# Graph network stack: the last stage projects with its three weights before it mixes the nodes, the diagonal part goes to VectorE and the bias to GpSimd

## The diff under test

The normed group x3 is first turned by TensorE (cross) and copied by ScalarE. Four products, one per batch, multiply it by the second and third weights together (project), and four more by the first weight (own). ScalarE copies the two projected tiles, and TensorE sums their products with the upper and lower triangle of the adjacency, directly with the nodes on partitions, so nothing is turned back. GpSimd adds the bias, held as a row on each partition, to x3 (add_bias). VectorE adds the own product times the diagonal of the adjacency (add_own, one operation from PSUM), and the fourth sum adds the mixed tile. The order in the VectorE round becomes: fourth sum of group k-4, third norm of k-1, own addition of k-3, third sum of k, the small operations. x3 has two buffers instead of four, and its sum with the bias has four. The declarations of semaphores are left out below.

```diff
@@ -338,11 +337,12 @@
 
         kept_r = Area(sb("kept_rounded", 4 * GC + 2 * 2 * P, F32R))
         w1_r = pair(kept_r, 2 * P)
-        assert kept_r.whole.shape[1] + 14 * P <= (LANES - 1) * 4 * LC
-        kept = Area(sb("kept_scratch", 14 * P + GROUPS * 18))
+        assert kept_r.whole.shape[1] + 15 * P <= (LANES - 1) * 4 * LC
+        kept = Area(sb("kept_scratch", 15 * P + GROUPS * 18))
         raw2 = {"w1": kept.take(2 * P), "w2": kept.take(2 * P), "w3": kept.take(3 * P), "hatT": kept.take(P),
                 "adjk": kept.take(3 * P)}
         nadj, nadjT, diag = kept.take(P), kept.take(P), kept.take(P)
+        bias_rows3 = kept.take(P)
         splits2 = [("w1", w1_r)]
         bn1_stats = kept.take(GROUPS * 2 * 6)
         bn2_stats = kept.take(GROUPS * 6)
@@ -363,11 +363,12 @@
 
 
         f3 = Area(sb("late_scratch", 21 * GC))
-        mix_f = [f3.take(GB * 3 * P) for _ in range(2)]
-        z_f, oT_f = f3.take(GC), f3.take(GC)
+        proj_f = [f3.take(GB * 2 * P) for _ in range(2)]
+        z_f, x3T_f = f3.take(GC), f3.take(GC)
         y3 = [f3.take(GC) for _ in range(2)]
         y4 = [f3.take(GC) for _ in range(2)]
-        x3_f = [f3.take(GC) for _ in range(4)]
+        x3_f = [f3.take(GC) for _ in range(2)]
+        rest_f = [f3.take(GC) for _ in range(4)]
         o_f = [f3.take(GC) for _ in range(2)]
         x2_back = [f3.take(GC) for _ in range(2)]
         hid_f = [[y3[u], y4[u]] for u in range(2)]
@@ -613,7 +615,7 @@
                 sp.wait_ge(gate_sums[lane], units_of(lane) * NGATE)
             for dst, src in ((raw2["w1"], W1T), (raw2["w2"], W2T), (raw2["w3"], W3), (nadj, adj), (nadjT, adjT)):
                 sp.dma_start(dst, src).then_inc(late_weights_in, 16)
-            sp.dma_start(out_bias, bias3.unsqueeze(1)).then_inc(late_weights_in, 16)
+            sp.dma_start(bias_rows3, bias3.unsqueeze(0).broadcast_to([P, P])).then_inc(late_weights_in, 16)
             for j, v in enumerate((b1, g1, be1)):
                 sp.dma_start(bn_cols[:, 2 * j:2 * j + 2], v).then_inc(late_weights_in, 16)
             for j, v in enumerate((b2, g2, be2)):
@@ -767,11 +769,21 @@
                     nc.gpsimd.tensor_tensor(shift_cols[:, (place % 2) * GB:(place % 2) * GB + GB],
                                             mean[:, GB:2 * GB], rstd[:, GB:2 * GB], ALU.mult).then_inc(shift4, 1)
 
+            def add_bias(g, place):
+                pool.wait_ge(x3_kept, g + 1)
+                wait_if(pool, y4_made, g - 3)
+                nc.gpsimd.tensor_tensor(by_batch(rest_f[place], GB), by_batch(x3_f[place % 2], GB),
+                                        bias_rows3.unsqueeze(1).broadcast_to([P, GB, P]), ALU.add).then_inc(biased, 1)
+
             for head in range(8):
+                if head:
+                    add_bias(head - 1, (head - 1) % 4)
                 do("rstds", 0, head, head % 4)
             with pool.Fori(2, GROUPS // 4) as i:
                 for at in range(4):
+                    add_bias(i * 4 + (at - 1), (at - 1) % 4)
                     do("rstds", 0, i * 4 + at, at)
+            add_bias(GROUPS - 1, (GROUPS - 1) % 4)
             for head in range(GROUPS, GROUPS + 4):
                 do("rstds", 0, head, head % 4)
 
@@ -934,15 +946,14 @@
                     wait_if(act, z_turned, g)
                     nc.scalar.activation(z_f, xcols(g), ACT.Identity, bias=bn_work[:, 14:15],
                                          scale=bn_work[:, 10:11]).then_inc(z_scaled, 1)
-                if what == "mixed":
-                    act.wait_ge(mixed, g * GB + part + 1)
-                    wait_if(act, w3_sums, g - 1)
-                    at = part * 3 * P
-                    copy(mix_f[place % 2][:, at:at + 3 * P], banks[:, 2 + part, 0:3 * P]).then_inc(mixes_kept, 1)
-                if what == "sums":
-                    act.wait_ge(w3_sums, g + 1)
-                    wait_if(act, o_turned, g)
-                    nc.scalar.activation(oT_f, banks[:, 1, :], ACT.Identity, bias=out_bias).then_inc(w3_kept, 1)
+                if what == "crossed":
+                    act.wait_ge(x3_turned, g + 1)
+                    wait_if(act, projected, g * 3)
+                    copy(x3T_f, banks[:, 1, :]).then_inc(x3T_kept, 1)
+                if what == "projected":
+                    act.wait_ge(projected, g * 3 + part + 1)
+                    wait_if(act, mix_sums, g - 1)
+                    copy(proj_f[place % 2][:, part * GC:(part + 1) * GC], banks[:, 4 + part, :]).then_inc(proj_kept, 1)
                 if what == "norm":
                     act.wait_ge(shift4, g + 5)
                     wait_if(act, out_stored[place % 2], (g - place % 2) * 8)
@@ -954,8 +965,8 @@
                                                    bias=shift_cols[:, at:at + 1], scale=rstd[:, GB + b:GB + b + 1])
                     ins.then_inc(out_ready, 1)
 
-            late_groups(act, [("norm", 0, 6), ("sums", 0, 4), ("scaled", 0, 0), ("mixed", 0, 3), ("mixed", 1, 3), ("mixed", 2, 3),
-                              ("mixed", 3, 3)], do)
+            late_groups(act, [("norm", 0, 6), ("scaled", 0, 0), ("projected", 0, 3), ("projected", 1, 3),
+                              ("crossed", 0, 2)], do)
 
 
         @block.vector
@@ -1082,6 +1093,8 @@
                 dve.wait_ge(hat_work_done, 1)
                 nc.vector.tensor_reduce(out=hat_work[:, 0:1], in_=nadj, axis=AX.X, op=ALU.add)
                 nc.vector.tensor_reduce(out=hat_work[:, 1:2], in_=nadjT, axis=AX.X, op=ALU.add)
+                nc.vector.tensor_reduce(out=hat_work[:, 6:7], in_=raw2["adjk"][:, 0:P], axis=AX.X, op=ALU.add)\
+                  .then_inc(own_scale_made, 1)
                 nc.vector.tensor_tensor(diag, nadj, ident, ALU.mult).then_inc(hat_work_done, 1)
                 dve.wait_ge(hat_work_done, 2)
                 nc.vector.tensor_reduce(out=hat_work[:, 2:3], in_=diag, axis=AX.X, op=ALU.add)
@@ -1262,9 +1275,10 @@
 
             def add_fourth(g, place):
                 st = late_cols(place % 2)[0]
-                dve.wait_ge(o_turned, g + 1)
+                dve.wait_ge(mix_sums, g + 1)
+                dve.wait_ge(own_added, g + 1)
                 wait_if(dve, out_ready, g - 1)
-                nc.vector.tensor_tensor(y4[place % 2], banks[:, 6, :], x3_f[place], ALU.add).then_inc(y4_made, 1)
+                nc.vector.tensor_tensor(y4[place % 2], banks[:, 2, :], rest_f[place], ALU.add).then_inc(y4_made, 1)
                 dve.wait_ge(y4_made, g + 1)
                 for b in range(GB):
                     ins = nc.vector.bn_stats(st[:, GB + b, :], y4[place % 2][:, b * P:(b + 1) * P])
@@ -1273,13 +1287,21 @@
             def norm_third(g, place):
                 _, _, _, mean, _, rstd = late_cols(place % 2)
                 dve.wait_ge(late_rstd, g + 1)
-                wait_if(dve, y4_made, g - 3)
-                wait_if(dve, mixed, (g - 3) * GB)
+                wait_if(dve, x3_turned, g - 1)
+                wait_if(dve, biased, g - 1)
                 for b in range(GB):
-                    ins = nc.vector.tensor_scalar(x3_f[place][:, b * P:(b + 1) * P],
+                    ins = nc.vector.tensor_scalar(x3_f[place % 2][:, b * P:(b + 1) * P],
                                                   y3[place % 2][:, b * P:(b + 1) * P], mean[:, b:b + 1],
                                                   rstd[:, b:b + 1], ALU.subtract, ALU.mult)
                 ins.then_inc(x3_kept, 1)
+
+            def add_own(g, place):
+                dve.wait_ge(projected, g * 3 + 3)
+                dve.wait_ge(biased, g + 1)
+                nc.vector.scalar_tensor_tensor(out=rest_f[place], in0=banks[:, 3, :], scalar=hat_work[:, 6:7],
+                                               in1=rest_f[place], op0=ALU.mult, op1=ALU.add).then_inc(own_added, 1)
+
+            dve.wait_ge(own_scale_made, 1)
 
             def late_round(k, at):
 
@@ -1287,11 +1309,13 @@
                 fourth = not isinstance(k, int) or k >= 4
                 if fourth:
                     ins = add_fourth(k - 4, at)
+                if not isinstance(k, int) or 1 <= k <= GROUPS:
+                    norm_third(k - 1, (at - 1) % 4)
+                if not isinstance(k, int) or 3 <= k < GROUPS + 3:
+                    add_own(k - 3, (at - 3) % 4)
                 if third:
                     ins = add_third(k, at)
                 ins.then_inc(late_work, 1)
-                if not isinstance(k, int) or 1 <= k <= GROUPS:
-                    norm_third(k - 1, (at - 1) % 4)
                 statistics(k, third, fourth, at)
 
             for k in range(8):
@@ -1536,28 +1560,36 @@
                     for b in range(GB):
                         ins = pe.transpose(banks[:, 0, b * P:(b + 1) * P], z_f[:, b * P:(b + 1) * P], ident)
                     ins.then_inc(z_turned, 1)
-                if what == "mix":
+                if what == "cross":
                     pe.wait_ge(x3_kept, g + 1)
-                    wait_if(pe, mixes_kept, (g - 1) * GB + part + 1)
```

(49 more changed lines are left out.)

## The computation

```python
def _L3_gnn_ref(x, W, adj, bias):          # x: batch, node, feature; W: 3 x 128 x 128
    adj_0 = jnp.diag(jnp.diagonal(adj))
    adj_1 = jnp.triu(adj, k=1)
    adj_2 = jnp.tril(adj, k=-1)
    h = jnp.einsum('bjf,kfo->kbjo', x, W)
    out = (jnp.einsum('ij,bjo->bio', adj_0, h[0]) + jnp.einsum('ij,bjo->bio', adj_1, h[1])
           + jnp.einsum('ij,bjo->bio', adj_2, h[2]))
    return out + bias[None, None, :]
...
x = _layernorm(x + _L2_gnn_ref(x, adj, ...), axis=-1)
x = _layernorm(x + _L3_gnn_ref(x, W, adj, bias), axis=-1)
```

## Baseline

| | before |
|---|---|
| median of three executions | 1471.83 us |
| span of the profiled execution | 1471.6 us |
| last stage, 1260 us to the end | about 212 us, 14% |
| 1300 to 1350 us: PE busy | 50.00 of 50 us |
| 1300 to 1350 us: DVE busy | 39.44 us |
| 1300 to 1350 us: ACT busy | 39.05 us |
| 1300 to 1350 us: POOL busy | 14.91 us |
| granted TensorE clock there | 1.00 of full speed |

### One profiled run, no edit

How to read it: one execution, slowest core, us unless ns; L and a number is a source line. 1 busy time by engine, 2 the same in 40 slices (tenths; PEclk the granted TensorE clock), 3 DMA queues, 4 the chain that set the end, 5 groups by cost and what they waited for, 6 DMA issues and landing times.

```text
span 1471.6 us, 28043 instructions
## 1 busy us (share of the span) xinstructions
PE 1373.1 (93%) x9268; PEld 1095.2 (74%) x9268; DVE 1113.8 (76%) x2527; ACT 1002.0 (68%) x1923; POOL 321.4 (22%) x620
## 2 busy tenths in 40 slices
PE   5999999999999999999768999999997799799997
PEld 5889889988988898899555777777775455455553
DVE  3577877877787788778548999999998455677775
ACT  3677477657747765776337888888886466477776
POOL 0011111112111121121113343344333000122232
PEclk9899899999999999999799999999999899899999
DMA  3000100010010001001000000000000000122221
GB/s 110 1 1 3 43 1 1 15 30 1 1 30 15 1 16 30 1 1 32 1 0 8 31 22 21 29 21 21 21 29 23 22 0 0 37 87 91 89 90 51
DMA packets 19520, 37.65 MB, mean 26 GB/s; under 512 B 3312, under 2 KB 4848, under 8 KB 19312
## 3 DMA queue, kind: packets, MB, share of 16 engines
q1 hardware_dynamic: 19440, 36.60, 7.6%
HBM read 19.81 MB, written 16.78 MB: 25 GB/s over the span
## 4 chain that ended last, share of the span: by engine, by line
PE 76%; DVE 14%; ACT 6%; issue 2%; POOL 1%; DMA 0%; SPq 0%; ACTq 0%; DVEq 0%; POOLq 0%
PE banks L406 13%; PE banks L407 13%; PE banks L408 13%; PE banks L1542 6%; PE banks L1549 6%; PE banks L1460 4%; PE banks L1509 4%; ACT early_scratch L827 3%; PE banks L1440 2%; PE banks L1454 2%; DVE x_all L521 2%; PE banks L1472 2%; PE banks L1433 2%; PE banks L1436 2%; PE banks L1484 2%
## 5 line engine op out<-in xcount | busy, mean ns | idle before, releaser
L406 PE MATMUL banks<-early_rounded 128*128 128x256 f32 (+3 forms) x1424 | 456.7, 321 | 42.0 <-DVE early_rounded L1048 26.5
L407 PE MATMUL banks<-early_rounded 128*128 128x256 f32 (+3 forms) x1424 | 454.9, 319 | 0.0
L408 PE MATMUL banks<-early_rounded 128*128 128x256 f32 (+3 forms) x1424 | 454.1, 319 | 0.0
L827 ACT ACTIVATE early_scratch<-banks,consts 128x256 f32<-128x256 f32 (+2 forms) x624 | 309.4, 566 | 107.9 <-PE banks L408 100.3
L406 PEld LDWEIGHTS banks<-early_rounded 128*128 128x128 f32 x1424 | 280.8, 197 | 64.3 <-issue 26.4
L407 PEld LDWEIGHTS banks<-early_rounded 128*128 128x128 f32 x1424 | 280.6, 197 | 15.3
L408 PEld LDWEIGHTS banks<-early_rounded 128*128 128x128 f32 x1424 | 280.8, 197 | 13.9
L682 POOL CAST early_rounded<-early_scratch 128x512 fp32r<-128x512 f32 (+2 forms) x160 | 89.0, 569 | 538.5 <-DVE early_scratch L1043 538.5
L782 ACT ACTIVATE attention_scratch<-banks 128x512 f32<-128x512 f32 x256 | 142.6, 595 | 67.7 <-PE banks L1460 49.7
L834 ACT ACTIVATE early_scratch<-early_scratch 128x512 f32<-128x512 f32 (+2 forms) x176 | 86.5, 518 | 56.2 <-DVE early_scratch L1034 44.5
L1043 DVE TENSOR_TENSOR early_scratch<-early_scratch 128x512 f32<-128x512 f32 (+2 forms) x176 | 92.0, 542 | 40.4 <-ACT early_scratch L834 36.6
(11 more groups left out here) (155 smaller groups left out, 2417.1 us busy)
## 6 DMA issues: line engine op xcount, KB each, us to landing
early_scratch<-in_x_dram SPq DMA_DIRECT2D x16, 512.0 KB, 3.6
x_away<-attention_scratch SPq DMA_DIRECT2D x32, 256.0 KB, 2.0
late_scratch<-x_away SPq DMA_DIRECT2D x32, 256.0 KB, 2.7
out_dram<-late_scratch SPq DMA_DIRECT2D x32, 256.0 KB, 2.0
x_all<-in_WihT_dram SPq DMA_DIRECT2D x1, 1024.0 KB, 8.4
x_all<-in_WhhT_dram SPq DMA_DIRECT2D x1, 768.0 KB, 8.9
wqkv<-in_Wqkv_dram SPq DMA_DIRECT2D x1, 192.0 KB, 8.6
kept_scratch<-in_W_dram SPq DMA_DIRECT2D x1, 192.0 KB, 2.4
```

The lines of the kernel that those rows point to most:

```text
L406: pe.matmul(out, wt[0], mv[0], start=start, stop=False)
L407: pe.matmul(out, wt[1], mv[0], start=False, stop=False)
L408: return pe.matmul(out, wt[0], mv[1], start=False, stop=stop)
L827: nc.scalar.activation(gate_f[lane][gate][:, 0:cols], bank(bank_set("lstm", n, unit), gate)[:, 0:cols], ACT.Tanh if gate == G else ACT.Sig ...
```

## Expected

TensorE was taken to bound the last stage before, VectorE with GpSimd's power after: 1.9 + (4.91 - 1.5) + 0.7 = 6.0 us a round, as before. With the ends at -1 us, 1471.0 us was predicted, range 1466 to 1479.

## Timing with the edit

About level: a run takes 0.24% less time than it did.

| | before | after |
|---|---|---|
| median of 20 executions | 1471.87 us | 1467.91 us |
| ratio, 95% interval | | 0.9976 [0.9967, 0.9985] |
| span of the profiled execution | 1471.6 us | 1467.8 us |
| 1300 to 1350 us: PE busy | 50.00 us | 45.13 us |
| 1300 to 1350 us: DVE busy | 39.44 us | 46.22 us |

A forecast was written before the change was run, and what follows sets the result against it.

The forecast's parts named there:

- TensorE held the round before, and its saving lies off the path afterwards: Last stage: TensorE sets the 6.03 us round before; afterwards VectorE with GpSimd holds 6.0 us, so TensorE's saving brings nothing.
- 0.9 us saved: TensorE's mixes and sums, last stage: moving columns fall from 3072 to 2560 per group, a sixth of some 5.5 us.
- The 0.2 us that were to be lost to weight loads at 128 columns: TensorE's diagonal product moves only 128 columns at a time and may give 0.2 us back; TensorE needs 5.1 to 5.4.
- VectorE with the power would hold the round at 6.0 us: Last-stage rounds: 1.9 us to the power, VectorE's 4.91 - 1.5, and 0.7 for the diagonal addition sum to 6.0 us.
- The own addition was priced at 0.7 us: VectorE's added diagonal addition in each last-stage round, priced as the like addition from PSUM: 0.7 us.
- The wait for the power was priced at 0.4 us: VectorE's third norm waits for GpSimd's power, there after 1.9 us; the fourth sum, half of 3.01 us, covers some.
- The new order of VectorE was called worse: VectorE's round: the third norm moves ahead of the third sum, so it waits for the power of the round just ended.
- GpSimd's bias might collide with VectorE's SBUF work and bring 1478 us: Strongest way to slower: this collision, or 0.25 us more per diagonal addition over 28 rounds; slower by over 0.3%: chance 0.3.
- The ends: First and last rounds of the last stage differ from the steady ones; together they change the time by -1 us.
- The start was to cost 2 to 3 us: First rounds of the last stage have no fourth sum to cover the power: 2 to 3 us longer together.
- The last four rounds were to give 1 us each, 4 us: Last four rounds of the last stage, bounded by TensorE alone: each about 1 us shorter.
- Within 0.3%: Whole kernel: time stays within 0.3% of before, chance 0.5; faster by more 0.2, slower by more 0.3.

## Afterwards

### Why the prediction was right, and where its steps missed

The main cause of the measured 4 us: in the steady rounds of the last stage TensorE's saving of 0.8 us lies off the path, because VectorE was given 1.1 us a round of addition, wait and longer spacing, which used up its idle time; only in the last rounds, where VectorE has less to do, does TensorE's shorter work shorten the program. The 27 steady rounds took the same (6.036 us before, 6.047 after), the start of the stage took 1.45 us more, and from the power of the last full round to the end of the program the time fell by 5.4 us (25.3 to 19.95). (The power is GpSimd's raising of the variance to -1/2, once a round.)

- **TensorE held the round before, and its saving lies off the path afterwards: right.** With the diagonal left out of the old kernel the round fell from 6.04 to 5.17 us, and the old kernel's TensorE had no idle time, so TensorE was the bound. After the change it waits 14.2 us in 140 us for VectorE's fourth sum, and 0.44 us more of transpositions in each round left the round at 6.044 us. Of the two sized terms, 0.9 us saved was good: one round of TensorE's work now adds up to 5.2 us (projections 1.73, own product 0.89, two sets of transpositions of 0.44 each, mixes 1.72), forecast 5.1 to 5.4. The 0.2 us that were to be lost to weight loads at 128 columns rested on no measured row and were not there, as the eight matmuls of the own product took 0.89 us where half the time of the 256-column ones is 0.86.
- **VectorE with the power would hold the round at 6.0 us: right in the mechanism and the sum, but the terms are off and made up for each other.** Most rounds take 5.96 us. The own addition was priced at 0.7 us and took 0.66: without it the mean round is 5.387 us. The wait for the power was priced at 0.4 us. It is 0.22 us of idle time in a single round, 0.19 us in the mean, and 0.30 us from start to start. Another 0.11 us, which the forecast did not have, comes from the small operations now standing directly behind the statistics that they read. With the norm back behind the third sum and the bias out of the way, both go and the mean round is 5.628 us, 0.42 less. The forecast also had no term for the turn of the loop: every fourth round takes 6.27 to 6.40 us instead of 5.96, which brings the mean to 6.047.
- **The new order of VectorE was called worse: only half right.** The norm's early place costs the 0.42 us, but it also keeps GpSimd's bias, which follows the norm, beside operations that read PSUM. With the norm moved back alone, the bias fell on the small operations, one of them took 1.26 instead of 0.17 us, and the kernel took 1483.7 us, 16 us more than the changed one. With the bias moved behind the power as well it took 1456.73 us, 11 us less than the changed one.
- **GpSimd's bias might collide with VectorE's SBUF work and bring 1478 us: a real mechanism that did not act in the steady rounds here.** In the changed kernel the small operation that was blocked in the other order has a median of 0.166 us. The collision shows once, in the first round without a third sum, where another small one took 0.80 us beside the bias.
- **The ends: the right signs, both sizes off.** The start was to cost 2 to 3 us and cost 1.45 (rounds 0 to 4 took 20.03 us, before 18.58). VectorE waited 1.13 us for the bare power in each of the first three rounds, and these, the third with an own addition in it, became 3.4 us longer together; but the round behind them took 5.63 us where it had taken 7.59, because the old kernel's VectorE waited 2.69 us in it for TensorE, and now it does not. That gain had been left out. The last four rounds were to give 1 us each, 4 us; they gave 5.4. The part that was forecast, less work on TensorE, came out at 3.8 us, but in two rounds (2.7 us) and the last mixes (1.1 us), not in four rounds. The term left out is the hand-over behind the last sums: ScalarE's bias and copy and the turning back, 1.46 us once on the path before and 0.03 us after. Together the ends were put at -1 us and were -3.9 us, which is nearly the whole distance between the 1471.0 us foretold and the 1467.91 us measured. "Within 0.3%" held, at 0.24% faster, but narrowly: the interval of the ratio reaches from 0.15% to 0.33% faster.

That TensorE bounds the end was tried alone: with the eight matmuls of the own product doubled in the last three groups, the end came 1.8 us later, the 0.89 us of each of the two that lie behind TensorE's last wait for VectorE. That the hand-over was worth 1.4 us is read from the two traces; no run tried it alone.

On the collision the Trainium skill has a rule, in "SBUF — State Buffer", section "Who interferes with whom": a VectorE instruction with two SBUF inputs contends with a GpSimd instruction that reads SBUF; the ports that they share are an exclusive lock, and the order of issue decides which of the two blocks. The trace agrees: the blocked operation takes both its inputs from SBUF, started 0.04 us after GpSimd's and ended 0.03 us after its end, while the sums from PSUM and the statistics beside the same bias stayed at 0.68, 0.75 and 0.87 us (the own addition takes 0.73 us in the order where the bias meets only its end).

### What to carry to other kernels

Before a change moves work from the engine that bounds a round, add up the row of the engine that takes it, with every wait that the new order lays bare: here VectorE had 1.13 us of idle time a round, and 0.66 us of addition and 0.42 us of the new order used it up, so the 0.8 us won on TensorE brought nothing in the rounds. Price the last rounds by themselves, by the chain of the trace: here a hand-over of 1.46 us counted once in full, and the shorter end was all that the change brought. When an operation is moved, look at what follows it on another engine: moving the norm moved GpSimd's bias, and that cost 1.07 us a round where the norm's move won 0.42.

### What the runs showed of the hardware that was not expected

- A VectorE operation of 8 columns took 1.22 us in the median, seven times its 0.166 us, when it started beside GpSimd's 1.27 us addition in SBUF. It shows as busy time of VectorE and not as a wait; the duration of that line gives it away.
- At a granted clock of 1.00 the matmul records of float32 products of 128 columns, each with its own weight load of 191 ns, followed each other every 0.11 us (eight in 0.89 us). Loads of that reported length overlapped and did not hold them back.
